# A graph network of two layers on one core: every second gather by index is issued behind the landing of the third ahead of it

## What was changed

In attention and relation, each even column from the fourth on waits for the landing of the column three before it, so no more than four gathers are between issue and landing. At the experts, the gathers of nodes do the same for even tiles; past `BACK_FROM`, where they alternate with the gathers that bring results back, each waits for the node gather two tiles before it; and the later results wait, each second one, for the result three before.

```diff
+UNDER_WAY = 4
...
     def gather_group(p, k, table, width, g):
...
             for s in range(half * 4, half * 4 + 4):
                 col = k * GRP + s
+                if s % 2 == 0 and col >= UNDER_WAY:
+                    landed, slot = divmod(col - UNDER_WAY + 1, GRP)
+                    p.wait_ge(s_gath[ring(landed) + slot], 16 * filled[g](landed, ring(landed) + slot))
                 p.indirect_dma_start(gath[:, ring(k) + s, 0:width], None, table,
...
         def gather_x(u):
             if u >= MOE_BODY:
                 p.wait_ge(turned, u - MOE_BODY + 1)
+            landed = u - (2 if u > BACK_FROM else UNDER_WAY - 1)
+            if landed >= 0 and (u % 2 == 0 or u > BACK_FROM):
+                p.wait_ge(s_gath[landed % MOE_BODY], moe_gathered(landed))
             p.indirect_dma_start(gath[:, u % MOE_BODY, 0:D], None, xn_tab,
...
         def bring_back(n):
...
+            landed = n - UNDER_WAY + 1
+            if BACK_FROM + n >= MOE_TILES and n % 2 == 0 and landed >= 0:
+                p.wait_ge(s_gath[back_slot(landed)], slot_filled(back_slot(landed), landed // GRP))
             if n >= GRP:
                 p.wait_ge(s_gath[back_slot(n)], slot_filled(back_slot(n), n // GRP - 1))
             p.indirect_dma_start(back_rows(n, 128), None, y_slots[0 if n < BACK_FIRST else 1],
```

## What the kernel has to compute

```python
edge_index = jnp.stack([src, dst])                      # 53,125 edges over 3,125 nodes of 256 features
x = x + gat(layernorm(x), edge_index, W, a_l, a_r)      # attention over edges, 4 heads of 64
x = x + ffn(layernorm(x))                               # the upper half of the nodes by a router, 256 -> 1024 -> 256
x = x + relation(layernorm(x), src, dst, edge_type)     # messages x[src] @ rel_W[type], mean by dst, plus x @ self_W
x = x + moe(layernorm(x))                               # 8 experts, the top 2 of each node, 256 -> 256 -> 256
```

## The kernel as it stood

| | us |
|---|---|
| time, median of 3 runs | 1909.1 (1908.01 to 1909.99) |
| the profiled execution: time | 1905.14 |
| the profiled execution: span | 1903.2 |
| busy in the span: TensorE / VectorE / ScalarE / GpSimd | 1427.2 / 1225.1 / 606.1 / 1329.2 |
| gathers of attention (L934, from `h_tab`), 464 | 446.3 busy, 946 to 962 ns each |
| gathers of relation (L934, from `y_tab`), 440 | 416.1 busy |
| mean granted clock of TensorE | 0.876 of full speed |

### Profiler output for the unedited kernel

The page is one execution under the profiler, slowest core; times in us unless marked ns, Lnnn a source line. Parts: engine busy times, 40 slices in busy tenths (PEclk is TensorE's granted clock), DMA queues, the critical chain, the costliest instruction groups (busy, mean ns, idle before and its releaser), DMA issues.

```text
span 1903.2 us, 23018 instructions
## 1 busy us (share of the span) xinstructions
PE 1427.2 (75%) x6382; PEld 946.7 (50%) x6382; DVE 1225.1 (64%) x2866; ACT 606.1 (32%) x1753; POOL 1329.2 (70%) x1335
## 2 busy tenths in 40 slices
PE   5566567778888887757999977677666777686993
PEld 3233245655656555545886434343333333365992
DVE  6999977788888987747334115454444444477655
ACT  0687511136666664132323320000000000015435
POOL 0688577777777777779886727777777777723666
PEclk8899778889999999888999988988977667766996
DMA  4011133445544443310201565333333333314556
GB/s 96 10 32 32 18 105 106 107 105 134 146 118 119 121 116 107 107 26 1 66 1 23 142 178 173 105 106 106 106 105 106 106 106 105 105 37 133 156 155 186
DMA packets 110952, 186.05 MB, mean 98 GB/s; under 512 B 31578, under 2 KB 78125, under 8 KB 110701
## 3 DMA queue, kind: packets, MB, share of 16 engines
q0 software_dynamic: 56480, 134.84, 27.2%
q1 hardware_dynamic: 54349, 49.75, 9.2%
HBM read 152.80 MB, written 31.43 MB: 97 GB/s over the span
## 4 chain that ended last, share of the span: by engine, by line
POOL 36%; PE 25%; DVE 18%; issue 14%; DMA 6%; DVEq 0%; ACT 0%; POOLq 0%; SPq 0%; ACTq 0%
POOL gath L934 31%; PE ps L975 6%; DVE hot_c L675 6%; PE ps L1450 4%; DMA gath<-y_tab,index_b 4%; PE ps L1414 4%; PE ps L1399 3%; DVE hot_r L666 2%; PE ps L1888 2%; PE ps L1899 2%; POOL acc_all L1834 1%; DMA gath<-h_tab,index_a 1%; POOL wide L1834 1%; POOL slot_tab_b L762 1%; DVE acc L966 1%
## 5 line engine op out<-in xcount | busy, mean ns | idle before, releaser
L975 PE MATMUL ps<-gath,hot 128*125 128x260 f32 (+1 forms) x1808 | 607.8, 471 | 284.4 <-DVE gath L1014 98.3
L975 PEld LDWEIGHTS ps<-gath,hot 128*125 128x125 f32 x1808 | 350.6, 219 | 501.4 <-DMA gath<-y_tab,index_b 174.5
L934 POOL DMA_INDIRECT gath<-h_tab,index_a x464 | 446.3, 962 | 149.6 <-issue 137.4
L934 POOL DMA_INDIRECT gath<-y_tab,index_b x440 | 416.1, 946 | 166.9 <-issue 123.1
L966 DVE TENSOR_TENSOR acc<-acc,ps 125x257 f32 (+1 forms) x672 | 284.1, 423 | 314.7 <-PE ps L975 285.4
L707 PE MATMUL ps<-hot_c,pay 125*128 125x440 f16 (+1 forms) x901 | 189.6, 362 | 67.8 <-ACT pay L696 65.1
L762 POOL DMA_INDIRECT slot_tab_b<-sent_word_b,sent_to_b x136 | 167.7, 1233 | 36.3 <-issue 36.3
L752 POOL DMA_INDIRECT slot_tab<-sent_word,sent_to x102 | 130.2, 1276 | 81.9 <-DVE sent_to L514 51.2
L696 ACT ACTIVATE pay<-hot_r,plan_b 125x128 f16<-125x128 f16 x578 | 172.0, 386 | 0.0
L707 PEld LDWEIGHTS ps<-hot_c,pay 125*128 125x128 f16 x901 | 86.3, 99 | 163.5 <-ACT pay L696 85.8
L1014 DVE TENSOR_TENSOR gath<-gath,ps 128x1024 f32<-128x1024 f32 x116 | 135.9, 1212 | 0.0
(11 more groups left out here) (360 smaller groups left out, 1969.4 us busy)
## 6 DMA issues: line engine op xcount, KB each, us to landing
y_tab<-ybuf SPq DMA_DIRECT2D x25, 448.0 KB
y_slots<-y_buf SPq DMA_DIRECT2D x64, 128.0 KB, 1.9
gath<-h_tab,index_a POOLq DMA_INDIRECT x464, 2.8
gath<-y_tab,index_b POOLq DMA_INDIRECT x440, 2.8
h_tab<-hbuf SPq DMA_DIRECT2D x25, 113.8 KB
xa<-in_x SPq DMA_DIRECT2D x1, 2800.0 KB
xa<-in_x SPq DMA_DIRECT2D x5, 560.0 KB
xn_tab<-acc SPq DMA_DIRECT2D x5, 560.0 KB
```

Of the source, the lines that this page charges most:

```text
L934: p.indirect_dma_start(gath[:, ring(k) + s, 0:width], None, table, bass.IndirectOffsetOnAxis(ap=index[g][:, col:col + 1], axis=0)).then_in ...
L975: ins = t.matmul(ps[0:NP, 4 + q % 2, 0:width], hot[:, s, :], gath[:, s, 0:width], start=(e == 0), stop=(e == n - 1))
```

## Forecast, written ahead of the run

GpSimd's issue of gathers was taken to bound attention and relation. Late landings were to cost about 8 us in attention, 2 in relation and 1 at the experts, a little absorbed: +10 us, 1919 us, range 1909 to 1931.

## On the chip

Slower: a run takes 2.6% more time than it did.

| | before | changed | ratio, 95% interval |
|---|---|---|---|
| time, median | 1908.6 us (8 runs) | 1958.6 us (8 runs, 1955.73 to 1962.24) | 1.0264 [1.0253, 1.0275] |
| span of the profiled execution | 1903.2 us | 1950.5 us | |

The kernel became 50 us slower. The forecast was 1919 us, and its range ended at 1931.

The account below looks back on a forecast made before the run.

Parts of the forecast that it names:

- The size of the sum: Whole kernel: late landings cost about 8 us in attention, 2 in relation, 1 at the experts; a little absorbed, +10 us.
- six to eight bursts of late landings: Attention: each burst of late landings holds GpSimd back 1 to 2 us, about 8 us in all.
- What bounds the stages: Attention and relation: GpSimd's issue of gathers, a 1.250 us step without a gap, is the bound; lost time isn't won back.
- a little would still be absorbed: Whole kernel: VectorE and TensorE have rows in hand, which absorbs a little of the loss, leaving +10 us.
- A wait that is met in time costs nothing: Relation: a gather that had to wait for TensorE's sum kept the same 0.30 us to the next.
- The usual wait is met about 0.9 us early: Gathers: column three before issued 3.75 us earlier, median landing 2.8 us, so the step stays 1.25 us.
- The strongest way to the other side: Only every second landing is tested, late ones delayed VectorE anyway: loss under 3 us, 1911 us; chance within 0.2% 0.24.

## Afterwards

### Why the prediction was wrong

**The main cause.** The kernel lost 50 us (1908.6 to 1958.6) because GpSimd, which issues gathers back to back every 1.25 us and sets the end of attention and relation, now stops, that is, stands idle for longer than the plain 0.30 us between two gathers, whenever the gather three ahead lands too late. The traces show 28.3 us in attention, 15.8 in relation and 2.9 at the experts. With the same number of waits aimed seven columns back the kernel took 1910.8 us, and aimed four back 1927.6, so the reach of the wait, and not its presence, costs the time.

**The size of the sum, 8 us in attention, 2 in relation and 1 at the experts: this step failed.** They measured 28.3, 15.8 and 2.9.

- For attention the prediction counted six to eight bursts of late landings of 1 to 2 us each, from a look at 10 us of the stretch in which the input is loaded. The stretch of that load, 90 us long, did lose 8.9 us, in eight stops. The other 19 us were lost where the prediction counted nothing: about 5 us before the load, most of it with no transfer of SyncE under way, and over 14 behind it.
- For relation it took the largest landing, 6.6 us in a view that begins at the eighth gather, for a single one. It belonged to the first twenty gathers, which all landed late (5.0 to 7.3 us in the first 18), while the DMA engines were 97% busy with the experts' weights: 8.3 us were lost in the first thirteen columns alone. The Trainium skill, "DMA: Bandwidth & Descriptors", section "SWDGE vs HWDGE vs iDMA", says that each DMA engine takes turns between the queues that GpSimd feeds and those of the other issuers. The trace fits this, with landings 6.2 us after issue there and 2.8 elsewhere, but does not show the turns themselves.
- It took every wait to be met by a landing within 3.5 us. That missed the second wait, told below. The landings of all gathers in the trace before, replayed against issue every 1.25 us with the bound of a single wait at every column, give 19.1 us in attention and 15.7 in relation; with the tighter bound where two waits stand they give 28.8 and 17.4.

**What bounds the stages: right.** The prediction said that GpSimd's issue bounds them and that GpSimd wins back nothing that it loses. A later last gather of relation by 44.3 us came out as a span longer by 47.3. That a little would still be absorbed, by rows that VectorE and TensorE have in hand, did not show.

**"A wait that is met in time costs nothing": right.** It was read from gathers that had waited for sums and kept the 0.30 us. With the wait seven columns back GpSimd was idle before no gather for longer than 0.3 us, with as many waits and an extra instruction at 214 of them.

**"The usual wait is met about 0.9 us early", and a landing costs past roughly 3.5 us: right for one wait, wrong for two.** The gather waited for was issued 3.75 us earlier. Where a gather has its landing as its only wait, it starts 0.26 us behind it, so the bound is 3.49 us. At every fourth column, from the fourth group of eight on, a wait for TensorE's sums stands beside it; there the start comes 0.74 us behind the landing and the bound is 3.01 us, only 0.2 us above the median landing. In the trace before, 99 of the 904 gathers landed later than 3.49 us and 169 later than 3.01. The columns with two waits made 21 of attention's stops and 16.6 of its 28.3 us. With the new wait kept at every fourth column only, where the other wait stands, the kernel took 1956.1 us; with it only at the columns between, as many of them, 1933.2. The replay gives 20 us between these two kernels, 12 from the second wait and 8 from their waiting for different landings. The Trainium skill, "Perfetto Trace Analysis", section "Identifying Dependency Chains", says that an instruction that waits on several engines may get semaphore instructions in front of it. This trace agrees, with 214 of them, of 17 ns each, and shows that it is not their own length that costs but the 0.48 us by which a landing must come sooner.

**The strongest way to the other side, under 3 us lost because only every second landing is tested: wrong.** Of the 69 landings later than 3.49 us in attention, 47 came in runs of two to five neighbours, as at the input load, and relation's first twenty in one run, so a test of every second one still meets most of the runs. Waits at one column in four, those with two waits, still cost 48 us.

**What stays open.** 7.7 of the 43.7 us that the stops add up to follow no landing at 0.26 or 0.74 us. In relation these are mostly columns 24, 114, 204, 294 and 384, 90 apart, where the landing waited for had long been in. At columns 204 and 384 the start trails the landing by 2.95 us, with the wait three columns back and with it four back, where the stop shrinks to 0.7 us each; seven back there is no stop. So these too cost only with a short reach. In attention they are columns 137 and 317, which wait for nothing at all and stop for 1.1 us each. What holds GpSimd up there is not known. Nor is it known what makes the late landings that stand beside no transfer of SyncE, whether later loads of the input and of the experts' weights would make the others fewer, and what the waits at the experts cost by themselves.

### What to carry to other kernels

Before a wait on a DMA's landing goes ahead of the engine that sets the pace, compare its reach with the latest landings and not with the median: here the median was 2.8 us, the latest above 7, and of the reaches of 3.75, 5.0 and 8.75 us only the last cost nothing in attention and relation. Read those landings over the whole stage, its start and every stretch, with other transfers among them or without; a maximum alone doesn't tell whether it is one or twenty. And count the waits that already stand on the same instruction, since here a second one made the first have to be met sooner.

### What the runs showed of the hardware

- GpSimd's gathers of 128 rows were issued every 1.25 us (0.95 busy, 0.30 between) with the DMA engines lightly and heavily used: at a DMA share of 0.97 the step was the same as at 0.38, and only the landing moved, from 2.8 to 6.2 us. A GpSimd row ends long before its data is in; the Trainium skill, "Perfetto Trace Analysis", section "DMA Instruction — SWDGE (GPSIMD)", says that it ends with the last descriptor written, and the trace agrees with 0.95 us against a landing at 2.8.
- From a landing to the start of the gather that waits for it alone, 0.26 us; with a second wait that was already met, 0.74 us, at each of 21 stops in attention. The profile names TensorE's sums as the releaser of many of these, though they had been made before.
- Late landings fall on nearly the same columns from one kernel to the next (161, 176, 192 to 194, 208 and 224 in attention, before and changed), so they could have been counted before. Many stand beside the program's own loads, but not all: 12 of attention's 69 landings later than 3.49 us came before 407 us, where SyncE issued nothing.
